# Ternary feed-forward of a two-layer network: weights kept in bf16, tokens split into three bf16 parts, quantization spread over three engines

**Trace summary.** How to read it: one execution, slowest core, us unless ns; L and a number is a source line. 1 busy time by engine, 2 the same in 40 slices (tenths; PEclk the granted TensorE clock), 3 DMA queues, 4 the chain that set the end, 5 groups by cost and what they waited for, 6 DMA issues and landing times. The chain is left out here.

```text
span 6286.1 us, 225455 instructions
## 1 busy us (share of the span) xinstructions
PE 5211.8 (83%) x92797; PEld 3210.6 (51%) x92797; DVE 4180.1 (66%) x5437; ACT 3481.7 (55%) x5538; POOL 3262.0 (52%) x2576
## 2 busy tenths in 40 slices
PE   3798688888569888989898988998898989888780
PEld 1243344444236555556565655655555656555560
DVE  4311767676358878778777778877777877777440
ACT  1132556556357666666666666766666766665220
POOL 0000575675256656656566655655565666656143
PEclk7899888889889999999999999999999999999795
DMA  1000000000010000000000000000000000000132
GB/s 47 0 0 3 13 10 14 13 12 11 30 32 15 13 15 13 15 19 15 12 15 12 14 18 12 15 12 14 12 14 19 15 12 14 12 14 7 66 106 32
DMA packets 129709, 115.79 MB, mean 18 GB/s; under 512 B 15200, under 2 KB 122112, under 8 KB 127744
## 3 DMA queue, kind: packets, MB, share of 16 engines
q1 hardware_dynamic: 122624, 92.64, 4.7%
q0 software_dynamic: 6144, 8.92, 0.8%
HBM read 83.92 MB, written 17.60 MB: 16 GB/s over the span
## 5 line engine op out<-in xcount | busy, mean ns | idle before, releaser
L1475 POOL TENSOR_TENSOR kda_kb<-kda_kb,kda_pr 128x512 f32<-128x512 f32 x384 | 465.3, 1212 | 693.4 <-PE kda_bank L1703 476.4
L2422 DVE TENSOR_TENSOR kda_kq<-kda_kq,kda_pr 128x1024 f32<-128x1024 f32 x384 | 661.6, 1723 | 1.5 <-PE kda_bank L1703 0.7
L1487 POOL TENSOR_TENSOR kda_kraw<-kda_kraw,kda_tq 128x1024 f32<-128x1024 f32 x192 | 571.0, 2974 | 57.7 <-ACT kda_tq L2023 57.4
L1481 POOL TENSOR_TENSOR kda_v<-kda_v,kda_tq 128x1024 f32<-128x1024 f32 x192 | 513.8, 2676 | 112.5 <-ACT kda_tq L2008 112.5
L527 POOL TENSOR_TENSOR ssm_wg<-ssm_wg,ssm_gm 128x512 f32<-128x512 f32 x256 | 351.7, 1394 | 305.3 <-ACT ssm_wg L922 305.1
L1802 PE MATMUL kda_bank<-kda_neg_i,kda_v 128*128 128x128 f32 x1024 | 233.1, 311 | 219.3 <-DVE kda_st L2452 147.3
L2174 ACT ACTIVATE kda_rr<-kda_bank 128x128 f32<-128x128 f32 x512 | 140.9, 275 | 419.3 <-PE kda_bank L1804 417.7
L1802 PEld LDWEIGHTS kda_bank<-kda_neg_i,kda_v 128*128 128x128 f32 x1024 | 177.0, 196 | 381.3 <-issue 282.6
L444 POOL MEMSET ssm_spread_f<- 32x256 f32 x1 | 0.3, 301 | 606.9 <-POOLq L102 606.9
L1582 PE MATMUL kda_bank<-kda_xnb,kda_w_v 128*128 (+1 forms) x512 | 297.4, 704 | 18.6 <-issue 16.3
L2440 DVE COPY kda_uu<-kda_bank 128x128 f32<-128x128 f32 x512 | 144.8, 283 | 246.9 <-PE kda_bank L1813 245.0
(11 more groups left out here) (409 smaller groups left out, 15079.8 us busy)
## 6 DMA issues: line engine op xcount, KB each, us to landing
kda_w_qk<-in_k_wq SPq DMA_DIRECT2D x64, 128.0 KB, 2.3
kda_w_qk<-in_k_wk SPq DMA_DIRECT2D x64, 128.0 KB, 2.2
kda_w_v<-in_k_wv SPq DMA_DIRECT2D x64, 128.0 KB, 2.1
kda_w_o<-in_k_wo SPq DMA_DIRECT2D x64, 128.0 KB, 2.0
ssm_w_in<-in_m_win SPq DMA_DIRECT2D x32, 192.0 KB, 2.7
kda_xnb<-normed SPq DMA_DIRECT2D x5, 1024.0 KB, 5.2
net_res<-in_x SPq DMA_DIRECT2D x1, 4096.0 KB, 12.6
normed<-first_xn SPq DMA_DIRECT2D x1, 4096.0 KB, 11.6
```

The lines of the kernel that those rows point to most:

```text
L1475: pool.tensor_tensor(side, side, prods(l, k)[:, :, 1:2].broadcast_to([P, n, hh]), ALU.mult).then_inc(m["kbs"], 1)
L1481: pool.tensor_tensor(v[:, l.p, :], v[:, l.p, :], tq[:, (i - 1) % 2, :], ALU.add).then_inc(m["v_add"], 1)
L1487: pool.tensor_tensor(kraw[:, 1, :], kraw[:, 1, :], tq[:, (i - 1) % 2, :], ALU.add).then_inc(m["q_add"], 1)
L2422: dve.tensor_tensor(side, side, prods(l, k)[:, :, 0:1].unsqueeze(1).broadcast_to([P, 2, n, hh]), ALU.mult).then_inc(m["sc"], 1)
```

**Starting point.**

| | us |
|---|---|
| time, median of 3 runs | 6293.85 |
| lowest and highest run | 6283.6, 6298.6 |
| profiled execution, its own time | 6287.9 |
| its span | 6286.1 |
| TensorE busy | 5211.8 (83%) |
| VectorE busy | 4180.1 (66%) |
| ScalarE busy | 3481.7 (55%) |
| GpSimd busy | 3262.0 (52%) |
| mean granted TensorE clock | 0.916 |

**Task.**

```python
def ternary_quant(w_fp32, g=64):
    w = w_fp32.astype(jnp.bfloat16)
    w_g = w.reshape(-1, g)
    scale = jnp.clip(jnp.mean(jnp.abs(w_g), axis=-1, keepdims=True), 1e-08, None)
    q = jnp.clip(jnp.round(w_g / scale), -1, 1)
    w_hat = (q * scale).reshape(w.shape)
    return w + jax.lax.stop_gradient(w_hat - w)
...
wq_gu = ternary_quant(w_gate_up)                  # (2048, 256)
gu = jnp.einsum('bsd,hd->bsh', x, wq_gu)          # x: 4 x 1024 x 256, f32
gate, up = jnp.split(gu, 2, axis=-1)
h = jax.nn.silu(gate) * up                        # 4 x 1024 x 1024
hn = rms_norm(h)
wq_p = ternary_quant(w_proj)                      # (256, 1024)
return jnp.einsum('bsh,dh->bsd', hn, wq_p)
...
x = L0_attn_input_
xn = _layernorm(x, axis=-1)
x = x + _L0_attn_ref(xn, ...) + _L0_ffn_ref(xn, L0_ffn_w_gate_up, L0_ffn_w_proj)
xn = _layernorm(x, axis=-1)
x = x + _L1_attn_ref(xn, ...) + _L1_ffn_ref(xn, ...)
```

**Change tried.** Quantization becomes a pipeline on two buffers: ScalarE makes the bf16 copy and the magnitude, TensorE the sums, VectorE the rest in seven passes a turn instead of thirteen, and the result goes to a bf16 tile. The mean and the floor become one pass, and the threshold is folded into the comparison. The weights are loaded in three transfers, each with its own semaphore. In the same block ScalarE and GpSimd split the normalized tokens into three bf16 tiles (high, middle, low), in 16 pieces. In the token loop each f32 product becomes three bf16 products with the same weights, and the hidden values are split in the same way by ScalarE and VectorE. The sums of squares are added on GpSimd, with one f32 product with ones for each tile instead of eight; GpSimd also scales and adds the output. The output product runs two turns behind the projection, and the loops are unrolled. Long runs of removed lines, which stand in the kernel above, and empty lines are left out of the diff.

```diff
--- before.py
+++ after.py
@@ -169,85 +169,138 @@
 def ternary_ffn(nc, res, xn, ones, w_gu, w_pr):
     GU, COLS = KD * 2 * F_H, KD * 2 * F_H + F_MT * DM
-    NQ = COLS // TW
+    NQ, NX = COLS // TW, KD * NT
     with Scope(nc, "ffn") as s:
-        wt = s.sb("wt", [P, COLS])
+        wq = s.sb("wq", [P, COLS], BF16)
+        x_hi, x_mid, x_lo = (s.sb(n, [P, KD, T], BF16) for n in ("x_hi", "x_mid", "x_lo"))
         with Scope(nc, "quant") as q:
-            group = q.sb("group", [P, P])
...
-            sum_ready, step = q.sem("sum_ready"), q.sem("step")
+            wt, group = q.sb("wt", [P, COLS]), q.sb("group", [P, P])
+            wb, mag, scale = q.sb("wb", [P, 2, TW], BF16), q.sb("mag", [P, 2, TW]), q.sb("scale", [P, 2, TW], BF16)
+            above, below, what = q.sb("above", [P, 2, TW]), q.sb("below", [P, 2, TW]), q.sb("what", [P, 2, TW])
+            diff, rest = q.sb("diff", [P, 2, TW], BF16), q.sb("rest", [P, 2, TW])
+            sum_ps = [q.ps(f"sum_ps{j}") for j in range(2)]
+            loaded = [q.sem(f"loaded{j}") for j in range(3)]
+            group_set, wb_set, mag_set, sum_set, scale_set, step, wq_set = (q.sem(n) for n in "group_set wb_set mag_set sum_set scale_set step wq_set".split())
+            hi_set, rest_set, mid_set, lo_set = (q.sem(n) for n in "hi_set rest_set mid_set lo_set".split())
+            cols = lambda i: slice(i * TW, (i + 1) * TW)
+            piece = lambda t, j: t[:, j % KD, (j // KD) * TW:(j // KD + 1) * TW]
             with nc.Block() as block:
                 @block.sync
                 def _(sp):
                     q.start(sp)
-                    sp.dma_start(wt[:, 0:GU].rearrange("p (k n) -> p k n", k=KD), w_gu.rearrange("(k p) n -> p k n", p=P)).then_inc(loaded, 16)
-                    sp.dma_start(wt[:, GU:COLS].rearrange("p (k n) -> p k n", k=F_MT), w_pr.rearrange("(k p) n -> p k n", p=P)).then_inc(loaded, 16)
+                    for k in range(KD):
+                        sp.dma_start(wt[:, k * 2 * F_H:(k + 1) * 2 * F_H], w_gu[k * P:(k + 1) * P, :]).then_inc(loaded[k], 16)
+                    sp.dma_start(wt[:, GU:COLS].rearrange("p (k n) -> p k n", k=F_MT), w_pr.rearrange("(k p) n -> p k n", p=P)).then_inc(loaded[2], 16)
+                @block.gpsimd
+                def _(pool):
+                    def remain(j):
+                        pool.wait_ge(hi_set, j + 2)
+                        if j > 1:
+                            pool.wait_ge(lo_set, j - 1 + 1)
+                            pool.wait_ge(mid_set, j - 1 + 1)
+                        pool.tensor_tensor(rest[:, j % 2, :], piece(xn, j), piece(x_hi, j), ALU.subtract).then_inc(rest_set, 1)
+                    def last(j):
+                        pool.wait_ge(mid_set, j + 2)
+                        pool.wait_ge(rest_set, j + 2)
+                        pool.tensor_tensor(piece(x_lo, j), rest[:, j % 2, :], piece(x_mid, j), ALU.subtract).then_inc(lo_set, 1)
+                    for j in range(NX + 1):
+                        if j < NX:
+                            remain(j)
+                        if j:
+                            last(j - 1)
                 @block.tensor
                 def _(pe):
-                    pe.wait_ge(group_ready, 4)
-                    with pe.Fori(0, NQ) as i:
-                        pe.wait_ge(mag_ready, i + 2)
-                        pe.matmul(sum_ps[:], group[:], mag[:], start=True, stop=True).then_inc(sum_ready, 1)
+                    pe.wait_ge(group_set, 4)
+                    for i in range(NQ):
+                        pe.wait_ge(mag_set, i + 2)
+                        if i > 1:
+                            pe.wait_ge(scale_set, i - 1 + 1)
+                        pe.matmul(sum_ps[i % 2][:], group[:], mag[:, i % 2, :], start=True, stop=True).then_inc(sum_set, 1)
+                @block.scalar
+                def _(act):
+                    def magnitude(i):
+                        act.wait_ge(loaded[min(i // (2 * F_H // TW), KD)], 17)
+                        if i > 1:
+                            act.wait_ge(wq_set, i - 1 + 1)
+                        act.activation(wb[:, i % 2, :], wt[:, cols(i)], ACT.Copy).then_inc(wb_set, 1)
+                        act.wait_ge(wb_set, i + 2)
+                        if i > 1:
+                            act.wait_ge(sum_set, i - 1 + 1)
+                        act.activation(mag[:, i % 2, :], wb[:, i % 2, :], ACT.Abs).then_inc(mag_set, 1)
+                    def first(j):
+                        act.activation(piece(x_hi, j), piece(xn, j), ACT.Copy).then_inc(hi_set, 1)
+                    def middle(j):
+                        act.wait_ge(rest_set, j + 2)
+                        act.activation(piece(x_mid, j), rest[:, j % 2, :], ACT.Copy).then_inc(mid_set, 1)
+                    act.wait_ge(group_set, 4)
+                    first(0)
+                    magnitude(0)
+                    magnitude(1)
+                    for j in range(max(NX, NQ)):
+                        if j + 1 < NX:
+                            first(j + 1)
+                        if j < NX:
+                            middle(j)
+                        if j + 2 < NQ:
+                            magnitude(j + 2)
                 @block.vector
                 def _(dve):
-                    dve.memset(group[:], 0.0).then_inc(group_ready, 1)
...
-                        dve.tensor_copy(wb[:], wt[:, ds(i * TW, TW)]).then_inc(step, 1)
+                    dve.memset(group[:], 0.0).then_inc(group_set, 1)
+                    dve.wait_ge(group_set, 2)
+                    dve.memset(group[0:QG, 0:QG], 1.0).then_inc(group_set, 1)
+                    dve.memset(group[QG:P, QG:P], 1.0).then_inc(group_set, 1)
+                    c = Count()
+                    for i in range(NQ):
+                        b = i % 2
+                        dve.wait_ge(sum_set, i + 2)
+                        dve.tensor_scalar(scale[:, b, :], sum_ps[b][:], 1.0 / QG, 1e-8, ALU.mult, ALU.max).then_inc(scale_set, 1)
+                        dve.wait_ge(scale_set, i + 2)
+                        dve.wait_ge(wb_set, i + 2)
+                        dve.scalar_tensor_tensor(out=above[:, b, :], in0=scale[:, b, :], scalar=257.0 / 512.0, in1=wb[:, b, :], op0=ALU.mult, op1=ALU.is_lt).then_inc(step, 1)
+                        c.up()
+                        dve.scalar_tensor_tensor(out=below[:, b, :], in0=scale[:, b, :], scalar=-257.0 / 512.0, in1=wb[:, b, :], op0=ALU.mult, op1=ALU.is_gt).then_inc(step, 1)
                         dve.wait_ge(step, c.up())
-                        dve.scalar_tensor_tensor(out=mag[:], in0=wb[:], scalar=-1.0, in1=wb[:], op0=ALU.mult,
-                                                 op1=ALU.max).then_inc(mag_ready, 1)
-                        dve.wait_ge(sum_ready, i + 2)
-                        dve.tensor_scalar(mean[:], sum_ps[:], 1.0 / QG, None, ALU.mult).then_inc(step, 1)
+                        dve.tensor_tensor(what[:, b, :], above[:, b, :], below[:, b, :], ALU.subtract).then_inc(step, 1)
                         dve.wait_ge(step, c.up())
-                        dve.tensor_scalar(scale[:], mean[:], 1e-8, None, ALU.max).then_inc(step, 1)
+                        dve.tensor_tensor(what[:, b, :], what[:, b, :], scale[:, b, :], ALU.mult).then_inc(step, 1)
                         dve.wait_ge(step, c.up())
-                        dve.tensor_scalar(thr[:], scale[:], 257.0 / 512.0, None, ALU.mult).then_inc(step, 1)
-                        c.up()
-                        dve.tensor_scalar(nthr[:], scale[:], -257.0 / 512.0, None, ALU.mult).then_inc(step, 1)
+                        dve.tensor_tensor(diff[:, b, :], what[:, b, :], wb[:, b, :], ALU.subtract).then_inc(step, 1)
                         dve.wait_ge(step, c.up())
-                        dve.tensor_tensor(above[:], wb[:], thr[:], ALU.is_gt).then_inc(step, 1)
...
-                        c.end()
+                        dve.tensor_tensor(wq[:, cols(i)], wb[:, b, :], diff[:, b, :], ALU.add).then_inc(wq_set, 1)
+        NM, R3 = NT * F_MT, 3
         g_ps, u_ps = [s.ps(f"g_ps{j}") for j in range(2)], [s.ps(f"u_ps{j}") for j in range(2)]
         y_ps, n_ps = [s.ps(f"y_ps{k}") for k in range(KD)], s.ps("n_ps")
-        sg, hid, sq = s.sb("sg", [P, 2, TW]), s.sb("hid", [P, 2, TW]), s.sb("sq", [P, 2, TW])
-        lnv, rstd, eps, y = s.sb("lnv", [P, TW]), s.sb("rstd", [P, TW]), s.sb("eps", [P, 1]), s.sb("y", [P, KD, TW])
-        proj_ready, silu_ready, hid_ready, sq_ready = s.sem("proj_ready"), s.sem("silu_ready"), s.sem("hid_ready"), s.sem("sq_ready")
-        out_ready, lnv_ready, rstd_ready, scaled, added = s.sem("out_ready"), s.sem("lnv_ready"), s.sem("rstd_ready"), s.sem("scaled"), s.sem("added")
-        hid_used, eps_set = s.sem("hid_used"), s.sem("eps_set")
-        gu_w = wt[:, 0:GU].rearrange("p (k n) -> p k n", k=KD)
-        pr_w = wt[:, GU:COLS].rearrange("p (k n) -> p k n", k=F_MT)
```

(198 more changed lines are left out.)

7 lines of the change are left out of this document (removed).

**After the run.** Change in run time: -1.8%.

| | before | after |
|---|---|---|
| time, median, us | 6295.02 (4 runs) | 6182.52 (4 runs) |
| lowest and highest run, us | 6283.6, 6298.6 | 6174.54, 6184.62 |
| span of the profiled execution, us | 6286.1 | 6172.8 |
| quantization block in the trace, us | 131.3 | 90.6 |
| token loop and its tail in the trace, us | 395.1 | 311.3 |

The ratio is 0.9822, with a 95% interval from 0.9805 to 0.9839: 112.5 us less. In the table the quantization block runs from VectorE's first memset in it to its memset for the loop, the loop from there to GpSimd's first memset of the state-space layer (82.2, 213.5 and 608.6 us before; 84.5, 175.1 and 486.4 us after). The two give 124.5 us; 11.2 us of it are lost again in stages whose code is the same, which leaves the 113.3 us between the two spans.

A forecast was written before the change was run, and what follows sets the result against it. Quantization was taken as bound by VectorE's chain and the token loop by TensorE, the feed-forward's time counting in full. Savings of 54 and 86 us, 140 us off 6293.85, gave 6154 us, range 6125 to 6190.

The forecast's parts named there:

- the 140 us forecast: Whole kernel: 54 us saved in quantization plus 86 us in the token loop, off 6293.85 us.
- The token loop: 86 us forecast: Feed-forward token loop: 64 turns at 3.9 us instead of 6.0; about 308 us with ends, start and tail, instead of 394.
- 35 us for seven ends: Token loop, tile ends: TensorE waits about 3 us for output-sum copies and about 2 us for the root with table loads.
- Quantization: 54 us forecast: Quantization block: shorter VectorE turns and weights landing sooner, less trailing token splits, save about 54 us.
- the turn: Quantization: VectorE's seven passes, 4.6 us, taken as 5.2 us with some GpSimd contention; 62 us for 12 turns.
- the trail: End of quantization: six of sixteen token-split pieces outlast the turns at about 3 us, 18 us, half hidden: 9 us more.
- the old turns: Quantization before the change: 12 VectorE-bound turns of 10.2 us fill 122 us.
- the earlier weights: Start of quantization: the first weights land sooner, 3 us less.
- contention of VectorE with GpSimd: Quantization turns: some contention from GpSimd raises a turn from 4.6 to 5.2 us.
- The rival that would have made it slower: Token loop: Copy passes reload ScalarE's table, four 1.28 us loads a turn, 480 us of loop, about 6330 us; slower 0.04.

**Why the prediction was right, and which of its terms were off.**

**Direction and size.** Forecast were 6154 us with a range of 6125 to 6190; measured were 6182.5 us against 6295.0 us, ratio 0.9822 (0.9805 to 0.9839). The main cause is as forecast: the feed-forward lies on the path from end to end, and it became 124.5 us shorter, 83.8 us in the token loop, where bf16 products take less of TensorE's time, and 40.7 us in quantization, where VectorE makes fewer passes. The gain was 27.5 us smaller than the 140 us forecast, and the time 7.5 us from the upper end of the range: quantization gave 13 us less, the loop 2, and 11 us were lost in stages that the change doesn't touch.

**The token loop: 86 us forecast, 83.8 measured.** The forecast took 0.215 us for a bf16 product against two instructions of 0.43 us for an f32 one; the trace shows starts 0.216 us apart. With f32 products put back into the new loop and all else left, the loop took 372.9 us instead of 311.3: the bf16 parts are worth 61.6 us, the order of the work and the norm's one product a tile together 22.2 us. An estimate shows how these 22.2 us come about: 56 f32 products fewer for the norm are 48 us (56 x 0.857), and waits of TensorE for VectorE's copy took 17.1 us of them back, the rest going in smaller losses that were not told apart. The ratio of the two products is 0.857 / 0.216, about 4. The Trainium skill, "FP8 and Floating Point Precision", section "TensorE Precision Notes", gives true f32 as four passes through the array; this trace agrees.

At the end of each tile of 512 tokens TensorE was forecast to wait 3 us for VectorE's copy of the output sums out of PSUM and 2 us for ScalarE's root, 35 us for seven ends. With that copy moved ahead of the next tile's hidden product (silu of gate times up, on VectorE) the loop fell by 26.6 us. Of these 17.1 are the seven waits of 2.44 us; five of the seven ends were followed by 3.4 us at 1.2 GHz, where half the work of 2.4 GHz is done, 8.5 us more. TensorE's waits for the low part of the hidden values stayed at 15.2 us in all. Seven of them, 1.65 us each, 11.6 us in all, come three turns behind the copy: ScalarE is then busy with the root and with three table loads of 1.28 us, for logarithm, exponential and the next silu, and makes the high and middle parts late, while VectorE's two passes on these parts took 0.69 and 0.68 us before the first such wait (timeline of the kernel after):

```profile
229.56 1.28 ACT L385 ACT_TABLE_LOAD   x1
...
231.38 0.61 ACT L364 ACTIVATE ffn_h_hi<-ffn_hid 128x512 bf16<-128x512 f32 x1
...
232.01 1.28 ACT L358 ACT_TABLE_LOAD   x1
...
234.54 0.68 DVE L454 TENSOR_TENSOR ffn_h_lo<-ffn_rest,ffn_h_mid 128x512 bf16<-128x512 f32 x1
...
235.28 0.39 PE L331 MATMUL ffn_y_ps<-ffn_h_lo,ffn_wq 128*128 128x512 bf16 x1 [1.65 <-DVE ffn_h_lo L454]
```

The other two waits for the low part, 1.78 and 1.88 us, stand at the end of the loop behind VectorE passes of up to 1.75 us. So the seven ends cost 38 us. That is close to the term by some luck: both waits were shorter than forecast, and the half clock, which the forecast left out, made up for it. The larger part is an order of two instructions and not a need of the work.

**Quantization: 54 us forecast, 40.7 measured; the mis-sized term is the turn.** A turn is VectorE's seven passes over 512 weight columns. The forecast allowed 5.2 us a turn, 62 us for twelve, and 9 us for pieces of the token split that trail behind them on GpSimd, 71 us together. The steady turn took 6.23 us, the last one, with GpSimd at work throughout, 9.2 us, all twelve 77.8 us; the trail was then 2.1 us, shorter than forecast, and the two 79.9 us together. (The other 4 us of the miss are small: the old turns took 119.4 us and not 122, and the earlier weights brought 1.8 us and not 3.) The reason is contention of VectorE with GpSimd, which the forecast named and priced too low: it allowed 0.6 us a turn, and the steady turn grew by 1.7 us (6.23 against 4.56 us undisturbed). With the new quantization alone in the old kernel, without the split, GpSimd was idle: a turn took 4.83 us, although its last pass was 0.27 us longer there, and the block 68.2 us; with the 32 subtractions moved from GpSimd to VectorE every pass of VectorE was back at 0.69 us, and the block took 85.0 us instead of 90.6. So the offload took 22 us of work (32 x 0.69) off VectorE and cost more than that: 23 us in longer passes (77.8 us less twelve undisturbed turns of 4.83 - 0.27 = 4.56 us) and the 2.1 us of trail. Undisturbed, three VectorE passes (0.69 us) and two GpSimd passes (1.15 us) of a turn make 4.37 us; on both engines at once they took 3.8 us (107.40 to 111.2 us), so little less than one after the other.

Not every pass is hit. In the token loop of the kernel after, the product with an operand in PSUM, the subtraction with both operands in SBUF and the copy out of PSUM took (minimum, median and maximum in ns):

```profile
L440 DVE TENSOR_TENSOR ffn_hid<-ffn_sg,ffn_u_ps x64: 673/686/689, 182.2 to 468.8; 128x512 f32<-128x512 f32 x64
```

```profile
L447 DVE TENSOR_TENSOR ffn_rest<-ffn_hid,ffn_h_hi x64: 678/1407/1749, 183.6 to 471.1; 128x512 f32<-128x512 f32 x64
```

```profile
L461 DVE COPY ffn_y<-ffn_y_ps x16: 678/681/692, 218.9 to 476.7; 128x512 f32<-128x512 f32 x16
```

Of these only the pass with two SBUF operands grows. By the timeline 41 of its 64 ran beside a GpSimd pass for more than 0.1 us, and all 41 took 1340 ns or more; the 23 others took at most 693 ns. Of the product with a PSUM operand 20 ran so beside GpSimd's work, of the copy 14, and none of them took more than 689 ns. The Trainium skill, "SBUF — State Buffer", section "SBUF: two separate sides", says that VectorE and GpSimd share a port pair, that a VectorE operation with two SBUF inputs takes it against a GpSimd one that reads SBUF, and that whichever starts first holds it for the whole instruction. This trace agrees on which passes are hit. On the lock it agrees in part: held for the whole of every pass, it would have made the five passes take at least 4.37 us, and they took 3.8.

**Stages outside the change: nothing forecast, 11.2 us lost.** The first layer norm ended 2.3 us later, the state-space layer took 1037.8 us instead of 1031.9, the last stages 410.4 instead of 407.8. Each kernel has one trace, and the runs of one kernel lie up to 17.5 us apart, so a few us in a stage can be the execution and not the kernel. The layer norm shows it: no changed code stands ahead of it, and it ended between 81.7 and 84.5 us in the six profiled kernels; its last products ran at half clock in the kernel after and at full clock in the kernel before. In the state-space layer every profiled kernel with the new, unrolled loop took 1037.8 to 1041.2 us, and those with the old loop 1031.0 and 1031.9, which speaks for an influence of the code ahead. The delta-rule layer, with the layer norm ahead of it, took 20 us less when only the quantization was exchanged, and that kernel's median time too lies 26 us lower than its quantization explains. The instructions are the same; the cause was not tried and stays open. For this reason the stages are compared here by their bounds in the traces.

**The rival that would have made it slower.** Reloads of ScalarE's table by the added Copy passes were forecast to give 6330 us. The trace has eight table loads for each of silu, logarithm and exponential, one per tile as before, and the Copy passes take 0.62 us: it did not happen.

**What to carry to other kernels.**

Before moving a pass from VectorE to GpSimd, look at what VectorE runs beside it: passes with two SBUF operands went from 0.69 to 1.5 us here, and taking 22 us of work back from GpSimd made the block 5.6 us shorter. Where a tile ends, try the pass that frees the PSUM banks ahead of any pass that waits on the next tile: that swap alone gave 26.6 us here. When f32 weights fit bf16 exactly, three bf16 products in place of one f32 product save a quarter of TensorE's time for it (0.65 against 0.86 us), so count first whether the other engines can make the splits below that new bound.

**What the runs showed of the hardware.**

- VectorE and GpSimd slow each other on 128x512 tiles: 0.69 to 1.52 us on VectorE's passes with two SBUF operands, 1.15 to 1.6 and 1.7 us on GpSimd. VectorE passes with an operand in PSUM stayed at 0.67 to 0.69 us throughout.
- After TensorE had idled 2.44 us at the end of a tile, the granted clock was 0.50 for 3.4 us at five of seven ends and stayed at 1.00 at two. With f32 products and waits of the same length it fell at two of seven.
- The same instructions of a later stage (the delta-rule layer and the layer norm ahead of it) took 4217.5 to 4241.3 us in one trace of each of six kernels.
